# Two reorderings in a four-layer kernel: an output half in layer 1, and routing beside an up product in layer 2

**Trace summary.** The page is one execution under the profiler, slowest core; times in us unless marked ns, Lnnn a source line. Parts: engine busy times, 40 slices in busy tenths (PEclk is TensorE's granted clock), DMA queues, the critical chain, the costliest instruction groups (busy, mean ns, idle before and its releaser), DMA issues. The chain is left out here.

```text
span 3441.4 us, 46451 instructions
## 1 busy us (share of the span) xinstructions
PE 3045.0 (88%) x14629; PEld 1851.1 (54%) x14629; DVE 2115.2 (61%) x6568; ACT 1393.6 (40%) x3126; POOL 1392.3 (40%) x981
## 2 busy tenths in 40 slices
PE   7849995999699997999999998799999659999888
PEld 4427773666355554455444544565666435555554
DVE  4569998995544424566666654422223468888787
ACT  4425664543366662344444443122332333333331
POOL 1426100656254441122222211143005598888883
PEclk9879997999799998999999998789999879999999
DMA  5577543332300001000000000312223200000000
GB/s 188 181 254 226 178 150 116 107 113 74 126 1 1 1 1 44 7 19 2 19 19 19 19 13 13 132 65 82 86 85 94 79 0 7 7 7 7 7 7 13
DMA packets 138092, 221.08 MB, mean 64 GB/s; under 512 B 12800, under 2 KB 106240, under 8 KB 137088
## 3 DMA queue, kind: packets, MB, share of 16 engines
q1 hardware_dynamic: 99040, 146.92, 13.0%
q0 software_dynamic: 18432, 50.36, 4.7%
q10 hardware_dynamic: 20384, 20.84, 1.8%
HBM read 107.45 MB, written 110.62 MB: 63 GB/s over the span
## 5 line engine op out<-in xcount | busy, mean ns | idle before, releaser
L2228 POOL TENSOR_SCALAR_AFFINE_SELECT a_probs<-a_probs 128x512 f32<-128x512 f32 x128 | 79.9, 636 | 547.0 <-ACT a_probs L2505 547.0
L3601 POOL TENSOR_TENSOR c_prod<-c_att,c_v 128x2048 f32<-128x2048 f32 x64 | 287.3, 4531 | 30.8 <-DVE c_att L3661 30.8
L2316 DVE CUSTOM_DVE_ANT_0 a_ps_s<-a_ps_s,a_hide_row,a_fmax 128x384 f32<-128x384 f32 (+3 forms) x512 | 247.8, 554 | 78.5 <-PE a_ps_s L2020 78.2
L3601 POOL TENSOR_TENSOR c_prod<-c_q,c_k 128x2048 f32<-128x2048 f32 x64 | 286.7, 4515 | 14.7 <-ACT c_k L4012 12.4
L1521 POOL TENSOR_TENSOR a_probs<-a_probs,a_causal 128x512 f32<-128x512 f32 (+1 forms) x96 | 157.3, 1650 | 218.2 <-ACT a_probs L1750 218.1
L1750 ACT ACTIVATE a_probs<-a_ps_s 128x512 f32<-128x512 f32 (+1 forms) x384 | 170.8, 538 | 121.4 <-PE a_ps_s L1390 121.4
L3435 PE MATMUL c_side<-c_w_e,c_h2T 128*128 128x512 f32 x448 | 210.8, 628 | 4.1 <-DVEq L3808 4.1
L2505 ACT ACTIVATE a_probs<-a_ps_s 128x512 f32<-128x512 f32 (+1 forms) x384 | 171.2, 535 | 76.4 <-PE a_ps_s L2042 75.8
L703 PE MATMUL p_side<-p_w_expert,p_sortedT 128*128 x636 | 171.3, 393 | 0.0
L2888 POOL DMA_INDIRECT b_rows<-y_scratch,b_slot_int x64 | 63.2, 988 | 239.8 <-issue 239.8
L3661 DVE TENSOR_REDUCE c_att<-c_prod 128x128 f32<-128x2048 f32 x64 | 143.3, 2278 | 19.8 <-POOL c_prod L3601 18.0
(11 more groups left out here) (508 smaller groups left out, 7288.8 us busy)
## 6 DMA issues: line engine op xcount, KB each, us to landing
p_sorted_in<-sorted_scratch SPq DMA_DIRECT2D x39, 512.0 KB
y_scratch<-p_y_out SPq DMA_DIRECT2D x39, 512.0 KB
sorted_scratch<-all_zero ACTq DMA_DIRECT2D x1, 12160.0 KB, 57.7
sorted_scratch<-all_zero SPq DMA_DIRECT2D x1, 9088.0 KB, 30.0
b_sorted_in<-sorted_scratch SPq DMA_DIRECT2D x17, 512.0 KB, 4.7
y_scratch<-b_y_out SPq DMA_DIRECT2D x17, 512.0 KB, 3.2
sorted_scratch<-all_zero ACTq DMA_DIRECT2D x1, 8192.0 KB, 32.0
all_x_res<-x SPq DMA_DIRECT2D x8, 512.0 KB, 5.0
```

The costliest lines, as they stand in the source:

```text
L2316: last = nc.vector.tensor_tensor_reduce(out=there, in0=there, in1=hide_row[:, (TT - 1 - t) * P:], scale=HD ** -0.5, scalar=fmax[i % 2][:, ...
L3601: nc.gpsimd.tensor_tensor(out, left[:, heads].broadcast_to([P, HALF, HEADS, HD]), right.broadcast_to([P, HALF, HEADS, HD]), ALU.mult).then ...
```

**Starting point.**

| | us |
|---|---|
| runs | 3442.56, 3438.62, 3440.87 |
| median | 3440.87 |
| profiled execution | 3443.17 |
| its span, first to last instruction | 3441.4 |
| TensorE busy | 3045.0 (88%) |
| VectorE busy | 2115.2 (61%) |
| ScalarE busy | 1393.6 (40%) |
| GpSimd busy | 1392.3 (40%) |
| mean granted TensorE clock | 0.930 of full |

**Task.**

```
layer 1 attn:  q, k, v = xn Wq.T, xn Wk.T, xn Wv.T      (16 heads of 16)
               phi = degree-2 features of the normalised q and k
               y = causal linear attention of phi(q), phi(k), v;   out = y Wo.T
layer 1 ffn:   out = xn @ ternary(weight).T * alpha + bias
layer 2 attn:  x1 = xn + future_attention(layernorm(xn))
               out = x1 + gelu(layernorm(x1) @ W_ff1) @ W_ff2
layer 2 ffn:   logits = xn @ router_w.T; the best 2 of 8 experts of each row, gates by softmax
               out = sum of gate * (silu(h1) * h2) @ down_proj[e],  h1, h2 = halves of xn @ up_proj[e]
```

**Modification.** In layer 1, slot 3 now issues score part 1 ahead of the second output half and part 2 behind it.

In layer 2's second phase the functions for the up product, the down product and the gelus take a range. Each batch's step of the routing loop is followed by one eighth of batch 1's up product on TensorE, and by its gelu on ScalarE. Behind the last routing product come `turn_h(2)`, the first half of `ff_down(1)` (row tiles 0 and 1), `count`, and the second half. VectorE normalises batch 2 ahead of the picking, ScalarE evicts its transposes ahead of the gates' exponential, and GpSimd computes batch 3's root after tile t = 7. What is computed stays the same.

```diff
             def slot3(i, before, after):
                 score(i, 3, 0)
                 attend(i, 2)
+                score(i, 3, 1)
                 if before:
                     output(i - 1, 1)
-                score(i, 3, 1)
                 score(i, 3, 2)
...
-            def ff_up(i):
+            def ff_up(i, first=0, end=NF):
...
-                for k in range(KD):
-                    pe.wait_ge(*side.when_freed("hn", i, k))
-                for n in range(NF):
+                if first == 0:
+                    for k in range(KD):
+                        pe.wait_ge(*side.when_freed("hn", i, k))
+                for n in range(first, end):
...
-            def ff_down(i):
+            def ff_down(i, first=0, end=TT):
...
-                pe.wait_ge(ff_added, ONE + i)
-                for n in range(NF):
-                    pe.wait_ge(*side.when_freed("ff", i, n))
-                for t in range(TT):
+                if first == 0:
+                    pe.wait_ge(ff_added, ONE + i)
+                    for n in range(NF):
+                        pe.wait_ge(*side.when_freed("ff", i, n))
+                for t in range(first, end):
...
-                last.then_inc(ff2_done, 1)
+                if end == TT:
+                    last.then_inc(ff2_done, 1)
...
                 turn_rows(b)
                 if b:
                     route(b - 1)
+                ff_up(1, b, b + 1)
             route(B - 1)
-            ff_up(1)
+            turn_h(2)
+            ff_down(1, 0, 2)
             count()
-            for i in range(1, B):
-                if i > 1:
-                    ff_up(i)
+            ff_down(1, 2, TT)
+            for i in range(2, B):
+                ff_up(i)
                 if i + 1 < B:
                     turn_h(i + 1)
                 ff_down(i)
...
-                if t == 8:
+                if t == 7:
                     ln.pool_rstd(pool, 3)
...
             h_moments(2)
+            normalise_h(2)
             dve.wait_ge(ones_set, ONE + 1)
             pick_experts()
             gates()
-            normalise_h(2)
             place()
...
-            def gelus(i):
-                act.wait_ge(ff2_done, ONE + i)
-                for n in range(NF):
+            def gelus(i, first=0, end=NF):
+                if first == 0:
+                    act.wait_ge(ff2_done, ONE + i)
+                for n in range(first, end):
...
                 row_columns(b)
+                gelus(1, b, b + 1)
+            h_columns(2)
             act.wait_ge(route_step, ONE + 13)
             nc.scalar.activation(gate[:, 1, :], gate[:, 0, :], ACT.Exp).then_inc(exped, 1)
-            for i in range(1, B):
+            for i in range(2, B):
                 gelus(i)
```

**After the run.** Run time went down by 0.66%.

The changed kernel takes 3421.22 us (median of five runs, 3419.07 to 3424.42), the kernel before 3442.56 in the same comparison (3438.62 to 3450.66): a ratio of 0.9934, 95% interval 0.9923 to 0.9944. That is 21.3 us between the medians, and 2.2 us over the forecast of 3419.

What follows compares the result with a forecast made beforehand. Bounds: in layer 1 ScalarE's squares hold TensorE; in layer 2 routing, count, place and scatter up to batch 4's root, then TensorE. Layer 1's 14.4 and layer 2's 8.2, 22.6 us off 3443.2 or 3440.9, gave 3419 (3409 to 3429).

Steps and rivals of the forecast that it cites:

- Layer 1's shift: Layer 1, batches 1 to 6: reordered score parts save 1.6 us per batch, 9.6 in all (9.0 to 12.0).
- Layer 1's clock: Layer 1's batch boundaries: of 4.8 us lost to the lower clock, half comes back, 2.4 (-1 to 4.8).
- rival 4: Layer 1's boundary never drops the clock and follows TensorE: 29 us gained in all, 3412; chance 13%.
- The last batch: Layer 1, batch 7: earlier squares let the last mask come sooner, 2.4 us shorter (1.6 to 3.3).
- The routing: Layer 2's routing: upper clock, eight rounds with slices in 36.7 us, count 8.6 us earlier (8.1 to 9.2).
- The row that spoke against the change: Routing: fully busy TensorE at clock 0.50, agreeing with a rule that transposes don't count as busy like matmuls.
- Behind the count: Layer 2: root for batch 4 8.6 us earlier, idle about 9 and 5 ahead of batches 3 and 4, 0.4 charged.
- Rival 1: Clock falls within layer 2's mixed rounds: in all eight 3456, chance 4%; from the third on 3448, chance 5%.
- Rival 2: Layer 1 keeps its pace through ScalarE's evictions, only layer 2's 8.2 us stay: 3433 to 3435; chance 6%.
- Rival 3: Layer 2's gain is swallowed by waits for GpSimd's roots, layer 1's 14.4 us alone: 3427; chance 9%.

Runs made afterwards that it cites:

- e8: Changed kernel with layer 1's second output half split, one quarter ahead of score part 2 and one behind it: 3418.76 us in one run.
- e2: Changed kernel with layer 1's move undone, so layer 2's edit alone: 3435.77 us, ratio 0.9969 to the kernel before.
- e3: Changed kernel with batch 1's up product in one piece behind the routing instead of in slices: 3442.37 us in one run.
- e4: Changed kernel with two slices of the up product and their gelus after every second batch's routing: 3432.36 us in one run.
- e1: Kernel before with layer 1's move alone: 3433.23 us, ratio 0.9965 to the kernel before.
- e6: Changed kernel with GpSimd's roots of batches 3, 4 and 5 after scatter tiles 3, 13 and 24: 3407.19 us, ratio 0.9878 to the kernel before.

**Why the prediction came out as it did.**

The sum was right, 22.6 forecast and 24.3 measured in the two stretches; the untouched stretches, at +5.6 in this pair of executions, hid the 1.7 that was gained over the forecast. That layer 1 came so close, 13.9 for 14.4, is partly luck: the clock between batches gave 2.4 more than forecast and the last batch 3.5 less. Layer 2's 10.5 lies over the upper end of its 6.5 to 9.5.

**Layer 1's shift, right.** Forecast 1.6 a batch, 9.6 in all. A batch now takes 46.88 six times over; against the undisturbed 48.57 that is 1.69, in all 10.1. Part 2 at 0.71, the keys behind the squares and ScalarE as the next bound came as told; `e8` shows that bound by lifting it.

**Layer 1's clock, mis-sized.** Half of the 4.8 excess was to come back, 2.4. All of it did: no batch from 1 to 6 shows the lower level any more, where before five of the six lost something beyond 48.57. That is 2.4 more than forecast. What rival 4 said of the boundary was true as to the clock, and not as to TensorE's 2.0 a batch, which ScalarE's evictions hold at 1.69.

**The last batch, wrong in sign.** Forecast -2.4, measured +1.1 (56.6 to 57.7). The mechanism held in its slot, 3.4 shorter up to the last attend's end; of that 1.3 is the clock, as 24 records of that attend took 2.79 at the lower level before, and the same 24 of the attend ahead of it 1.48 at the upper one. The 2.1 that are left are near the forecast. What the step lacked was the clock elsewhere: as slot 1 begins it falls for 6.8 us, where before it did not, and slots 0 to 2 take 3.0 more (30.6 for 27.6). Behind the last attend it is 1.5 more, since the fall of 3.4 us that lay on that attend before now lies on the transposes (1.86 for 1.09) and the first output products. Together +1.1. Every kernel with the edit in batches 1 to 6 shows this fall, 7.2 to 8.5 us behind the batch's start; in `e2`, without it, the first fall comes at 16.0, in the kernel before at 40.1. The term for the clock was worked out for the boundaries between batches and not for the one batch behind which none follows. Why the fall comes in slot 1 there is not shown.

**The routing, right in mechanism and a little dearer than it came.** Rounds of 4.59 were forecast, with the clock up; they took 4.38. The term at fault is the small products: 1.92 was taken with the drain included (the tail by which a row outlasts the start of the next), and behind them the next product starts 1.71 after their start (2212.99 to 2214.70), as it does not wait for the drain. Eight times 0.21 is 1.7 of the 1.8 by which the routing is shorter than its 36.7. So the count is 9.9 earlier, not 8.6, 0.7 over the upper bound of 9.2.

The row that spoke against the change: 2.6 of the 4.4 us of a round are transposes and small products, and the clock stayed at 1.00, whereas the same instructions without slices ran at 0.50. The Trainium skill, "TensorE: Matmul & The Clock Gate", Part 4 (PE-mode transpose), says that transposes don't count as a busy TensorE in the way that matmuls do. The kernel without slices agrees, its clock falling with no more idle than the 0.33 above, though its stretch holds small products too, so that the transposes' part in it is not shown; the mixed rounds show that here it is not enough to bring the clock down as long as a slice follows each time. In pairs it was.

**Behind the count, the balance right and its parts not.** Idle of about 9 and 5 was forecast ahead of batches 3 and 4: 9.99 and 2.71 came. Behind the first the clock was down for longer (down product 16.01, before 14.54 behind 3.96), so TensorE reached batch 4's transposes later and waited less; as these hang on GpSimd's root, it cost nothing, and the 0.4 charged for it was not paid. After the 2.71 the clock held (13.98), where before, after 2.66, it fell (the rows below are of the kernel before, the second its first transposes of the experts):

```profile
2334.43 15.66 PE L2711 MATMUL b_ps_y<-b_w_ff,b_gelu 128*128 128x256 f32 x64
...
2378.50 0.60 PE L2749 MATMUL b_side<-all_ident,b_sorted_in 128*128 128x128 f32 x4
```

That gave 1.7 back, of which a wait of 1.25 for batch 5's root took the most; the prediction did not name that wait. From count to experts the time is 0.6 shorter in all, so the stretch gained 10.5 instead of 8.2.

**The rivals.** Rival 1 did not come, but `e3` and `e4` show that it is near: lumps twice as long undo the routing's gain. Rival 2 fell with `e1`, rival 4 with the evictions, as said above. Rival 3 was wrong for the count's gain and right in a part that the prediction itself told: at the end of batch 1's down product TensorE was 17.7 us ahead (68.2 us from the routing's start before, 50.5 after), of which 10.5 reached the experts, and `e6`, with the roots out of the way, brought 10.2 more.

**What to carry to other kernels.**

A stretch of small products and transposes that ran at the lower clock took in dense work here at no cost, as that work stood in small pieces between the small steps; twice as long lumps at half as many places lost the gain. Where a chain of another engine (here scatter and roots) hangs on one product, bring that product forward, and then look at once at what stands in that chain ahead of what TensorE wants next: three roots moved up by some tiles were worth as much at the experts' start as the whole mixing (10.2 and 10.5). A reordering that lifts a wait can let the clock fall elsewhere, so an untouched neighbour belongs in the sum.

**What was not expected of the hardware.**

The place of a fall repeats in some kernels closely and in others not. With layer 1's new order the last batch went to the lower level, as its slot 1 began, 7.26 us behind the batch's start in one execution of the changed kernel and 7.24 in the other, and at 7.16 to 7.87 in the seven other kernels with the same layer 1 up to there. With the old order it fell at 40.1 in the kernel before and at 16.0 in `e2`, which have the same code up to there. In these two, batches ahead of the last had dropped the clock too, at places and for times that differ between them; whether that is the cause is not shown.

Idle of nearly the same length ahead of the same transposes left the clock low once (2.66, then 15.66 for the down product) and high once (2.71, then 13.98). What TensorE did before differs: behind its earlier wait of 3.96 the kernel before had recovered early (14.54 for the down product), the changed one, behind 9.99, late (16.01). Why the second fall did not come was not settled.
